# Four graph layers on eight cores: attention scores and a relu kept in PSUM, with new orders of the engines

**Profiler page.** How to read it: one execution, slowest core, us unless ns; L and a number is a source line. 1 busy time by engine, 2 the same in 40 slices (tenths; PEclk the granted TensorE clock), 3 DMA queues, 4 the chain that set the end, 5 groups by cost and what they waited for, 6 DMA issues and landing times.

```text
span 193.6 us, 4307 instructions; the slowest of 8 cores (192.2 to 193.6 us)
## 1 busy us (share of the span) xinstructions
PE 178.1 (92%) x1388; PEld 173.0 (89%) x1388; DVE 155.6 (80%) x502; ACT 123.8 (64%) x291; POOL 97.1 (50%) x174
## 2 busy tenths in 40 slices
PE   6429999998999999999899997999999999999892
PEld 6419999898998999889899996999999999999892
DVE  2286969999988899999989789888577778777734
ACT  2075788776875586367757797386773795676510
POOL 1375468867575353075509668004826213742372
PEclk9955999999999999999999999999999999999999
DMA  4899985200000400000000000000011000101113
GB/s 122 214 289 266 295 212 75 78 3 0 0 3 0 110 3 0 2 0 0 3 0 5 0 0 3 0 0 5 2 54 59 0 0 3 54 3 54 56 54 110
DMA packets 12918, 10.37 MB, mean 54 GB/s; under 512 B 992, under 2 KB 12768, under 8 KB 12896
## 3 DMA queue, kind: packets, MB, share of 16 engines
q1 hardware_dynamic: 12896, 10.10, 19.1%
HBM read 8.00 MB, written 2.10 MB: 52 GB/s over the span
## 4 chain that ended last, share of the span: by engine, by line
PE 55%; DVE 24%; issue 6%; POOL 5%; DMA 4%; ACT 4%; SPq 1%; DVEq 0%; ACTq 0%; POOLq 0%
PE bank L865 15%; PE bank L866 15%; PE bank L867 15%; DMA x<-in_x_dram 4%; PE bank L881 4%; PE bank L974 3%; DVE z_s L666 3%; DVE x L738 3%; DVE stats L645 2%; POOL rstd L375 2%; DVE near_lo_s L686 2%; DVE score_s L626 1%; ACT z_s L478 1%; DVE alpha_s L800 1%; DVE hT_lo_s L694 1%
## 5 line engine op out<-in xcount | busy, mean ns | idle before, releaser
L369 POOL TENSOR_SCALAR var_eps<-mean_var 128x2 f32<-128x2 f32 x32 | 8.5, 265 | 62.6 <-DVE mean_var L653 61.9
L865 PE MATMUL bank<-w_hop_lo,hT_hi_s 128*128 128x256 f32 (+1 forms) x96 | 28.2, 294 | 1.3 <-DVE hT_lo_s L694 1.3
L645 DVE BATCH_NORM_STATS2 stats<-x 128x6 f32<-128x256 f32 x64 | 23.7, 412 | 5.0 <-DMA x<-in_x_dram 4.8
L866 PE MATMUL bank<-w_hop_hi,hT_lo_s 128*128 128x256 f32 (+1 forms) x96 | 27.1, 282 | 0.0
L867 PE MATMUL bank<-w_hop_hi,hT_hi_s 128*128 128x256 f32 (+1 forms) x96 | 26.9, 281 | 0.0
L375 POOL TENSOR_TENSOR rstd<-var_eps,minus_half 128x2 f32<-128x2 f32 x32 | 23.8, 743 | 0.7
L881 PE MATMUL bank<-ident,z_s 128*128 128x128 f32 x96 | 15.5, 287 | 6.8 <-ACT z_s L478 6.0
L478 ACT ACTIVATE z_s<-x,shift,rstd 128x256 f32<-128x256 f32 x32 | 17.4, 594 | 6.1 <-POOL shift L389 6.1
L465 ACT ACTIVATE hT_hi_s<-bank 128x512 fp32r<-128x512 f32 x24 | 14.3, 596 | 8.1 <-PE bank L881 7.9
L865 PEld LDWEIGHTS bank<-w_hop_lo,hT_hi_s 128*128 128x128 f32 x96 | 18.1, 189 | 1.3 <-issue 1.3
L881 PEld LDWEIGHTS bank<-ident,z_s 128*128 128x128 f32 x96 | 11.6, 147 | 8.3 <-ACT z_s L478 6.6
(11 more groups left out here) (153 smaller groups left out, 672.7 us busy)
## 6 DMA issues: line engine op xcount, KB each, us to landing
x<-in_x_dram SPq DMA_DIRECT2D x7, 256.0 KB, 6.9
out_dram<-x SPq DMA_DIRECT2D x7, 256.0 KB, 2.1
adj<-in_adj_dram SPq DMA_DIRECT2D x4, 256.0 KB, 6.8
adjT<-in_adj_t_dram SPq DMA_DIRECT2D x4, 256.0 KB, 7.2
qkv_s<-in_w_t_dram SPq DMA_DIRECT2D x2, 256.0 KB, 7.8
hid_s<-in_w_dram SPq DMA_DIRECT2D x2, 256.0 KB, 6.2
floored_s<-in_wk_dram SPq DMA_DIRECT2D x2, 256.0 KB, 9.8
x<-in_x_dram SPq DMA_DIRECT2D x2, 128.0 KB, 2.7
```

The lines of the kernel that those rows point to most:

```text
L645: last = nc.vector.bn_stats(stats[l][j][:, g, :], xs[j][:, g, :])
L865: nc.tensor.matmul(out_ap, lh, rl, start=start, stop=False, skip_group_check=True)
L866: nc.tensor.matmul(out_ap, ll, rh, start=False, stop=False, skip_group_check=True)
```

**Old kernel.**

- time, median of 3 runs: 195.25 us (195.18 to 195.5)
- profiled execution, span: 193.6 us
- TensorE matmul busy: 178.1 us (92%), 1388 matmuls
- VectorE busy: 155.6 us (80%), 502 instructions
- ScalarE busy: 123.8 us (64%), 291 instructions
- GpSimd busy: 97.1 us (50%)
- chain that ended last: TensorE 55%, VectorE 24%, issue 6%, GpSimd 5%, ScalarE 4%, DMA 4%
- TensorE's longest waits: for `z` of layer one (ScalarE), 6.0 us in 2 waits
- TensorE's wait for the weighted rows at line 1015: 0.6 us, once

**Task.**

```python
# third: graph convolution, three times
x = relu(adj @ (x @ W1) + b1)
x = relu(adj @ (x @ W2) + b2)
out = adj @ (x @ W3) + b3

# fourth: attention and diffusion
Xw = X @ Wv + bv
sj = Xw @ aw[:d, 0]
si = Xw @ aw[d:, 0]
e = leaky_relu(sj[:, None, :] + si[:, :, None] + ab[0], negative_slope=0.2)
alpha_matrix = A * exp(e)
transition = alpha_matrix / (sum(alpha_matrix, axis=-1, keepdims=True) + 1e-12)
for k in range(3):
    H = H + Xk @ Wk[k] + bk[k]
    Xk = transition @ Xk
return relu(H)
```

**Modification.** The scores stay in the PSUM bank in which the transposes left them: ScalarE adds the column and takes the leaky relu there in one pass (Prelu), then the exponent there, and VectorE multiplies by adj from there. VectorE's leaky step is gone, and so are the SBUF buffers for scores and exponents. The relu of `hid2` is also written back to its bank. The two columns of a graph are made in one VectorE step. The lists of all engines are rewritten. A new buffer `spare` takes the start-up uses of the dropped buffers.

```diff
             def hidden2(j):
...
-                    last = nc.scalar.activation(hid[j][:, c, :], v[:, c, :], ACT.Relu, bias=bias_hid2[:, c:c + 1])
-                last.then_inc(read["hid2"], 1)
+                    last = nc.scalar.activation(v[:, c, :], v[:, c, :], ACT.Relu, bias=bias_hid2[:, c:c + 1])
+                last.then_inc(got["hid2_relu"], 1)

             def hidden2_hi(j):
-                act.wait_ge(read["hid2"], j + 1)
+                act.wait_ge(got["hid2_relu"], j + 1)
                 wait_slot(act, "hid2T", j, mm["supp3"])
                 nc.scalar.activation(hid2T[j][0][:].rearrange("p c g n -> p (c g n)"),
-                                     hid[j][:].rearrange("p c m -> p (c m)"), ACT.Copy).then_inc(hi["hid2"], 1)
+                                     view("hid2", j, fc * 2 * P), ACT.Copy).then_inc(hi["hid2"], 1)
...
             def att_rows(j):

                 act.wait_ge(mm["att_rows"], j + 1)
-                wait_slot(act, "score", j, got["expo"])
                 v = view("att_rows", j, 2, P)
                 for g in range(2):
-                    last = nc.scalar.activation(score[j][:, g, :], v[:, g, :], ACT.Identity,
-                                                bias=att_col[j][:, g, 1:2])
-                last.then_inc(read["att_rows"], 1)
+                    last = nc.scalar.activation(v[:, g, :], v[:, g, :], ACT.Prelu, bias=att_col[j][:, g, 1:2],
+                                                alpha=LEAKY_SLOPE)
+                last.then_inc(got["score"], 1)

             def exponent(j):
-                act.wait_ge(got["leaky"], j + 1)
-                wait_slot(act, "expo", j, got["alpha"])
-                if j < DEPTH["expo"]:
-                    act.wait_ge(bias_made, hops)
-                nc.scalar.activation(expo[j][:], score[j][:], ACT.Exp).then_inc(got["expo"], 1)
+                act.wait_ge(got["score"], j + 1)
+                v = view("att_rows", j, 2 * P)
+                nc.scalar.activation(v, v, ACT.Exp).then_inc(got["expo"], 1)
...
             def hidden2_lo(j):
                 dve.wait_ge(hi["hid2"], j + 1)
                 h, l = hid2T[j]
-                nc.vector.tensor_tensor(l[:].rearrange("p c g n -> p (c g n)"), hid[j][:].rearrange("p c m -> p (c m)"),
+                nc.vector.tensor_tensor(l[:].rearrange("p c g n -> p (c g n)"), view("hid2", j, fc * 2 * P),
                                         h[:].bitcast(F32).rearrange("p c g n -> p (c g n)"),
-                                        ALU.subtract).then_inc(got["hid2"], 1)
+                                        ALU.subtract).then_inc(read["hid2"], 1)
...
-                    nc.vector.tensor_copy(att_col[j][:, g, 0:1], v[:, feat:feat + 1])
-                    nc.vector.tensor_scalar(att_col[j][:, g, 1:2], v[:, feat + 1:feat + 2], att_bias[:, 3:4], None,
+                    nc.vector.tensor_tensor(att_col[j][:, g, :], v[:, feat:feat + 2], att_shift[:],
                                             ALU.add).then_inc(got[f"att_col{g}"], 1)
...
-            def leaky_relu(j):
-                dve.wait_ge(read["att_rows"], j + 1)
-                s = score[j][:]
-                nc.vector.scalar_tensor_tensor(s, s, LEAKY_SLOPE, s, ALU.mult, ALU.max).then_inc(got["leaky"], 1)
-
             def alpha_rows(j):

                 wait_slot(dve, "alpha", j, mm["trans"])
                 dve.wait_ge(got["expo"], j + 1)
+                if j < DEPTH["alpha"]:
+                    dve.wait_ge(bias_made, hops)
+                v = view("att_rows", j, 2, P)
                 for g in range(2):
-                    last = nc.vector.tensor_tensor_reduce(alpha[j][:, g, :], of_pair(adj_sb, j)[:, g, :],
-                                                          expo[j][:, g, :], 1.0, ROW_SUM_EPS, ALU.mult, ALU.add,
+                    last = nc.vector.tensor_tensor_reduce(alpha[j][:, g, :], v[:, g, :], of_pair(adj_sb, j)[:, g, :],
+                                                          1.0, ROW_SUM_EPS, ALU.mult, ALU.add,
                                                           row_sum[j][:, g:g + 1])
-                last.then_inc(got["alpha"], 1)
+                last.then_inc(read["att_rows"], 1)
```

The lists of orders change from their first lines on; the last two lines of TensorE's:

```diff
-    att_rows/7 diff_z/6 diffuse1/5 trans/7 diffuse1/6 diff_z/7 diffuse0/6 diffuse0/7 diffuse1/7
...
+    diffuse0/4 att_rows/6 trans/5 diffuse1/4 turn3/7 diff_z/5 diff_y0/7 diff_y1/7 diffuse1/5 att_rows/7 trans/6
+    diffuse0/5 diff_z/6 trans/7 diff_z/7 diffuse1/6 diffuse0/6 diffuse0/7 diffuse1/7
```

More of the change, by code:

```diff
@@ L35 @@
     "z2": 2, "near1": 1, "near2": 1, "hid2T": 1, "support": 1, "adjT_again": 3, "hid": 2, "z3": 2, "hT3": 3,
-    "diff": 3, "score": 2, "expo": 2, "alpha": 2, "transT": 2, "floored": 2, "qk_prod": 2,
+    "diff": 3, "alpha": 2, "transT": 2, "floored": 2, "qk_prod": 2,
 }
 TENSOR = """
-    turn0/0 turn0/1 sage_y/0 sage_y/1 turn0/2 sage0/0 sage1/0 sage_y/2 turn0/3 sage0/1 sage1/1 sage0/2 turn0/4
-    sage_y/3 sage1/2 sage_y/4 turn1/0 sage1/3 sage0/3 turn1/1 qkv1/0 qkv0/0 qkv1/1 turn0/5 adj_k/0 qkv0/1
@@ L43 @@
[L43 to L47, removed]
@@ new lines @@
+    sage_y/3 sage0/2 sage_y/4 sage1/3 turn1/0 turn0/5 turn1/1 sage0/3 qkv0/0 qkv1/0 sage1/4 sage_y/5 adj_k/0 turn1/2
+    turn0/6 logit_row/0 qkv1/1 sage1/5 qkv0/1 sage0/4 adj_k/1 sage0/5 prob_col/0 logit_row/1 turn1/3 qkv0/2 qkv1/2
+    prob_col/1 sage_y/6 qkv0/3 adj_k/2 qkv1/3 turn0/7 logit_row/2 sage0/6 near1/0 adj_k/3 sage_y/7 prob_col/2 hid1/0
+    near1/1 sage1/6 turn1/4 logit_row/3 sage1/7 turn1/5 hid1/1 near2/0 qkv0/4 sage0/7 qkv1/4 hid2/0 near1/2 adj_k/4
+    near2/1 qkv0/5 prob_col/3 supp3/0 hid2/1 turn1/6 logit_row/4 qkv1/5 hid1/2 adj_k/5 gcn0/0 gcn1/0 supp3/1
@@ new lines @@
+    prob_col/4 logit_row/5 qkv0/6 qkv1/6 near1/3 turn1/7 near2/2 adj_k/6 gcn0/1 gcn1/1 hid1/3 hid2/2 prob_col/5
+    near1/4 qkv0/7 qkv1/7 turn3/0 logit_row/6 supp3/2 adj_k/7 near2/3 hid1/4 gcn0/2 prob_col/6 logit_row/7 gcn1/2
+    diff_y0/0 near1/5 near2/4 hid2/3 diff_y1/0 turn3/1 hid1/5 hid2/4 att_rows/0 near1/6 supp3/3 near2/5 diff_y1/1
+    prob_col/7 diff_y0/1 supp3/4 gcn1/3 att_rows/1 gcn0/3 hid2/5 turn3/2 trans/0 hid1/6 gcn1/4 gcn0/4 diff_z/0
+    diff_y1/2 diff_y0/2 diffuse0/0 near2/6 trans/1 att_rows/2 supp3/5 near1/7 turn3/3 diffuse1/0 diff_z/1 hid2/6
@@ new lines @@
+    diff_y1/3 diff_y0/3 gcn0/5 hid1/7 trans/2 diffuse1/1 att_rows/3 gcn1/5 diffuse0/1 near2/7 supp3/6 diff_z/2 gcn1/6
+    trans/3 turn3/4 hid2/7 gcn0/6 diff_y1/4 diff_y0/4 diff_z/3 att_rows/4 supp3/7 diffuse1/2 diffuse0/2 turn3/5
+    diffuse1/3 gcn1/7 gcn0/7 trans/4 diff_y0/5 diff_y1/5 diffuse0/3 turn3/6 att_rows/5 diff_z/4 diff_y1/6 diff_y0/6
+    diffuse0/4 att_rows/6 trans/5 diffuse1/4 turn3/7 diff_z/5 diff_y0/7 diff_y1/7 diffuse1/5 att_rows/7 trans/6
+    diffuse0/5 diff_z/6 trans/7 diff_z/7 diffuse1/6 diffuse0/6 diffuse0/7 diffuse1/7
@@ L69 @@
[L69 to L77, removed]
+    scale0/0 split/0 turn0/0 split/1 scale0/1 split/2 turn0/1 scale0/2 adj_hi/0 sage_y/0 scale0/3 adj2_hi/0 adj_hi/1
@@ new lines @@
+    turn0/2 split/3 sage1/0 sage0/0 adj_hi/2 scale0/4 sage_y/1 sage_y/2 turn0/3 sage1/1 sage0/1 scale0/5 adj2_hi/1
+    turn0/4 adj_hi/3 sage_y/3 sage1/2 sage0/2 adj_hi/4 sage_y/4 adj2_hi/2 split/4 turn1/0 sage1/3 turn0/5 sage0/3
+    split/5 turn1/1 split/6 adj_hi/5 qkv1/0 split/7 split/8 qkv0/0 scale0/6 sage_y/5 split/9 turn0/6 turn1/2 sage1/4
+    softmax/0 qkv1/1 sage1/5 qkv0/1 sage0/4 softmax/1 qkv0/2 turn1/3 sage0/5 adj_hi/6 scale0/7 qkv1/2 sage_y/6
+    scale2/0 adj_hi/7 qkv0/3 turn0/7 qkv1/3 softmax/2 near1/0 scale2/1 sage0/6 sage_y/7 near1/1 sage1/6 turn1/4
@@ new lines @@
+    sage1/7 hid1/0 near2/0 qkv0/4 softmax/3 turn1/5 scale2/2 qkv1/4 hid1/1 hid2/0 hid2_hi/0 sage0/7 split_att/0
+    near1/2 near2/1 supp3/0 hid2/1 turn1/6 softmax/4 qkv1/5 qkv0/5 hid2_hi/1 scale2/3 adj2_hi/3 supp3/1 hid1/2 qkv0/6
+    qkv1/6 softmax/5 near1/3 near2/2 scale2/4 turn1/7 scale3/0 hid2/2 hid2_hi/2 near1/4 qkv0/7 qkv1/7 turn3/0 hid1/3
+    supp3/2 softmax/6 near2/3 scale2/5 hid1/4 near1/5 scale3/1 adj2_hi/4 diff_y0/0 softmax/7 near2/4 hid2/3 hid2_hi/3
+    diff_y1/0 scale2/6 hid1/5 turn3/1 att_rows/0 hid2/4 hid2_hi/4 exponent/0 supp3/3 near1/6 near2/5 transition/0
@@ new lines @@
+    diff_y1/1 diff_y0/1 scale3/2 att_rows/1 exponent/1 supp3/4 turn3/2 hid2/5 trans/0 adj2_hi/5 hid2_hi/5 adj2_hi/6
+    diff_z/0 hid1/6 transition/1 diff_y0/2 diff_y1/2 scale3/3 adj2_hi/7 scale2/7 supp3/5 att_rows/2 near1/7 trans/1
+    exponent/2 near2/6 turn3/3 transition/2 diff_z/1 hid2/6 hid2_hi/6 trans/2 diff_y1/3 diff_y0/3 hid1/7 att_rows/3
+    exponent/3 scale3/4 supp3/6 transition/3 near2/7 diff_z/2 turn3/4 trans/3 hid2/7 hid2_hi/7 diff_y1/4 diff_z/3
+    diff_y0/4 att_rows/4 exponent/4 supp3/7 scale3/5 turn3/5 transition/4 trans/4 scale3/6 diff_y0/5 turn3/6
@@ L78 @@
+    att_rows/5 exponent/5 diff_y1/5 diff_z/4 transition/5 diff_y0/6 diff_y1/6 scale3/7 trans/5 att_rows/6 exponent/6
```

(63 more changed lines are left out.)

38 lines of the change are left out of this document (5 added, 33 removed).

**After the run.** The edit saved 3.1% of the run time.

| | time, us | ratio to the kernel before (95% interval) |
|---|---|---|
| kernel before | 195.26 (195.18 to 195.5, 4 runs) | |
| kernel after | 189.4 (188.31 to 192.23, 4 runs) | 0.9686 (0.965 to 0.9723) |

The kernel is 3.1% faster, about 6 us. The profiled execution of after spans 185.3 us (before: 193.6); it belongs to the quickest of the four runs, which is one reason why the difference of the spans is larger than that of the times. The cores also agree less than before: in the other two runs that the ratio counts the slowest core took 186.8 and 187.0 us, the median core 184.3 (before, in the profiled execution: 193.6 and 192.5), for a reason that no run here shows.

The account below looks back on a forecast made before the run. VectorE was taken to bound the middle, TensorE 120 to 180 us; gains of 0.6 (tail), 0.3 (leaky step) and 0.3 us (column steps) sum to 1.2, so 194.0 us; forecast 194.2 us, between 192.4 and 196.3.

Parts of the forecast that it names:

- VectorE leads through the middle, TensorE behind it: From 60 to 95 us VectorE, busy 33.39 of 35 us, sets the pace; from 120 to 180 us TensorE does.
- The new orders can be worth as much in either direction: Whole kernel: rewritten lists could gain or lose as much as the 1.2 us sum, which has no term for them.
- nothing in the lists shortens the first 28 us: Start of the kernel: the prediction saw nothing in the new orders that shortens the first 28 us.
- The dropped steps, 6.2 us of VectorE, buy little, 1.2 us in all: Leaky step 3.8 us, column copies 2.4; relief mostly after 105 us, where TensorE limits, so only 1.2 us gained.
- 0.6 in the middle: Middle of the chain: 0.3 us from the leaky step, 0.3 from one 0.15 us column step on two or three passes.
- The parts are added up: Whole kernel: gains of 0.6, 0.3 and 0.3 us were summed to 1.2 us, giving 194.0 us.
- A bank held longer as the way to a slower kernel: From 110 us: score bank held about 2 us longer, TensorE stands 0.2 to 0.3 us per pair; 196.4 us; slower: 0.26.
- The tail gives back at most 0.6 us: End of the kernel: TensorE waited only 0.6 us for the weighted rows, so at most that comes back.

**Why the prediction was wrong.**

The main cause of the gain is the new order of the engines' work between 28 and 95 us, a part in which none of the new operations on the scores has yet run. There TensorE passes 525 matmuls where it passed 486 (medians of the cores), 4.5 us at the pace of 260 in 30 us; at 180 us the changed kernel is 58 matmuls, 6.7 us, ahead. With the new orders and the old way to the scores that count was 523.5; with the new way to the scores and the old orders 488. The second cause is the new way to the scores, which adds most of the 21 matmuls gained from 95 to 120 us (207 with it and 194 without in the old orders, 215 and 196.5 in the new ones) and without which the lead is lost again: the new orders with the old way to the scores took 198.24 us.

The mechanism, as far as the runs show it: VectorE paces this part (26.4 of the 35 us from 60 to 95 us of the chain that ended last before), and in the old orders its passes from SBUF to SBUF kept meeting large GpSimd passes and stood still. The attention of layer two added to x took 725 ns in the mean and 480 in the median before, 472 and 474 after; all such lengthening up to 95 us was 7.8 us before and 2.3 after. Cutting 24 large GpSimd passes to one column of each graph, which leaves out the low part of the products with adj and most of the third layer's bias, brought 20 of the 39 matmuls and 2.3% in the old orders (190.81 us), and nothing in the new ones (189.41 us). Up to 95 us none of those passes stood in the chain before, and VectorE waited for GpSimd only 0.2 us, so there they cost by lengthening VectorE's passes and not by their own length; from 95 to 120 us, where GpSimd has 7.3 us of the chain, this isn't separated. The other 19 matmuls are not settled: they may be meetings with the residual add of layer one, which stayed (3.2 us of lengthening were left in that run), or the sequence itself.

The steps of the prediction, one by one:

- VectorE leads through the middle, TensorE behind it. Right. But the prediction took VectorE's 33.39 busy us of 35 as work. 5.4 us of it was standing still, and that could be seen before the change: the attention added to x took 725 ns in the mean, while another VectorE pass of the same operation and shape, which reads PSUM, took 470.
- The new orders can be worth as much in either direction as the dropped steps, 1.2 us. This is the step that failed. Their worth was put at nothing in the sum, with no reason but that nothing in the lists shortens the first 28 us. That is so (TensorE passes 6.5 matmuls fewer there), but the orders brought 39 matmuls, about 4.5 us, right behind it, in the very part where VectorE was said to lead.
- The dropped steps, 6.2 us of VectorE, buy little, 1.2 us in all, because they fall where TensorE is the limit. In the old orders that is about what they did: with the new way to the scores alone the kernel took 193.75 us, 0.7% or 1.4 us less. That the size agrees is partly luck: the 1.2 us were made up of 0.6 at the end and 0.6 in the middle, while the trace shows 13 matmuls, 1.5 us, from 95 to 120 us, and nothing behind. In the new orders the step isn't true any more: with the leaky step and its way through SBUF put back, the kernel lost 2.0% (ratio 0.9885 instead of 0.9686), 3.9 us for 3.8 us of VectorE's work. Once TensorE gets its data early enough to run without a gap from 95 us on, a step that goes from ScalarE to VectorE and back to ScalarE is no longer free; whether its work or the waits on that way cost the time wasn't separated.
- The parts are added up. They don't add: the new orders with all of the old way to the scores gave a time 1.7% longer (in the median core none: 192.45 us against 192.5), the new operations in the old orders 1.2% longer, both together 3.1% shorter. A forecast that prices operations and orders apart can't get this.
- A bank held longer as the way to a slower kernel. The mechanism exists, but it was another bank: not that of the scores but that of hid2, whose relu now stays in PSUM until VectorE has made the low half. In the old orders TensorE waited 3.8 us for it, and giving the relu back to SBUF took the time from 197.71 to 193.75 us. The new lists let hid1 of pair 5 start before the low half of hid2 of pair 3, which the two SBUF buffers of the kernel before would have forbidden; so they use that relu in PSUM rather than suffer from it. One wait of 1.4 us for that half is left in the slowest core, behind a late load (below).
- The tail gives back at most 0.6 us. In line with the trace after: its chain ends without a VectorE step of the scores, and TensorE no longer waits for the weighted rows. It is too small to matter.

The forecast direction was right, with a chance of 0.56, but by its small term: the large one wasn't in the sum. The 194.2 us, and the lower end of 192.4, were too high because the largest term was left at zero.

**What to carry to other kernels.**

Look for groups whose mean is well above their median, or above another pass of the same shape, before taking an engine's busy time as work: here, on VectorE, it pointed at GpSimd passes over SBUF that ran beside it, and moving them apart, or reading from PSUM, gave that time back. A change of operations and the order that is made for it are one change: here the order alone, and all the new operations alone, gained nothing, so neither can be dropped because it failed by itself. A step taken out of a busy engine is worth little where another engine is the limit, and can be worth as much as its own length once the order has no slack left: price it in the order it will run in.
